# Chain chunks transferred among the last experts, and another order in the first normalization of a fused two-layer kernel

## The chip, the cores and the metric

The kernel runs on all 8 cores of one Trainium2 chip, without talk between them. The time is device microseconds of the slowest core. TensorE multiplies matrices, VectorE (DVE in the rows), ScalarE (ACT) and GpSimd (POOL) work element by element, SyncE (SP) issues the DMA transfers.

## The reference

Two layers on x of shape (4, 256, 256) with a context of shape (4, 256, 64). Cut to what matters here:

```python
x = x + _L0_xattn_ref(ctx, _layernorm(x), Wq, Wk, gamma_raw)   # adjacency from ctx, top 76 of 256 kept
x = x + _L0_ffn_ref(_layernorm(x), router, 16 experts)         # top 4 of 16 experts per token
x = x + _L1_xattn_ref(_layernorm(x), ctx, Wq, Wkv, Wout)       # 16 heads, causal
x = x + _L1_ffn_ref(_layernorm(x), in_gamma, ..., out_beta)    # 4 steps on the last token, then gated broadcast

def _L0_ffn_ref(x, ...):
    logits = x @ router_weight.T + router_bias
    top_val, top_idx = top_k(logits, 4); scores = scatter(softmax(top_val))
    gate, up = split(x @ gate_up_proj[e] + bias[e])
    out = ((clip(up) + 1) * gate * sigmoid(1.702 * gate)) @ down_proj[e] + bias
    return (out * scores).sum(over e)
```

The last feed-forward block runs a chain of small products on the last token of each sequence only, and adds its result to every token.

## The kernel before

Each core does half of one sequence: 128 own tokens, plus the last token of the sequence as an extra column, column 0 (`TC` = 129 columns). Activations lie with features on partitions, in two tiles of 128 (`KT` = 2).

**Stages.** First the adjacency `adj` and the top-76 mask of layer 0 (until about 22 us), then the first normalization and the router (to about 28 us), then the 16 experts (to about 77 us), then attention of layer 1 interleaved with the chain of the last token, then gates and the last normalization.

**First normalization** (lines 414 to 459 on TensorE, 1094 to 1118 on VectorE, 989 to 998 on GpSimd). TensorE adds `adj` to the residual `res0t` in tokens-on-partitions form (`x1t`, lines 419 to 427); before that `warm_rounds(9, 10, 2)` runs two 128x512 matmuls on constants (line 345). VectorE takes statistics of it (`bn_stats`, line 1099), GpSimd raises the variance to the power -1/2 (`x1_power(0)`, line 990), VectorE forms the normalized own tokens `xnt` (line 1111), TensorE transposes them back (line 450), and VectorE and ScalarE copy the halves into `xn` (lines 1115, 815). The last column goes another way: `x1last` (line 1104), its sums on TensorE (line 437), its variance (lines 1107, 1108), `x1_power(1)`, and two columns of `xn` (line 1113). Meanwhile TensorE forms `x1` in two blocks `adjusted(m)` (lines 443 to 445), one ahead of the transposes and one behind. GpSimd also forms the residual `res0` (line 998), which only line 1118 reads. Each engine runs its instructions in the order in which they are written; a wait holds all behind it.

**Experts.** For expert e TensorE runs `gate_up(e)` (line 481, or 478 for the three experts 1 to 3 whose weights are split into two half-precision parts) and then `down(e - 3)` (line 499 or 496). The results g, u, t and h lie in rings of four. VectorE and ScalarE run their part of expert e, and between experts they split the weights of the chain: `chunk(i)` for i = 0 to 12 (`NCHUNK` = 13). ScalarE rounds a chunk of 256 KB to half precision (line 866), VectorE forms the remainder (line 1166) and releases the staging buffer (`chain_lo`). Chunk i is split behind expert 5 + i * 10 // 13, that is at experts 5, 5, 6, 7, 8, 8, 9, 10, 11, 11, 12, 13, 14.

**Transfers.** SyncE issues all of them, into one queue. Its order: small inputs, experts 1 to 3, 0 and 4 to 9, `late` and `rows`, chunks 0 to 3 into the four staging buffers (line 325), expert 10, experts 11 to 15 (line 311; 11 to 13 wait until a split of an early expert, `w_lo`, has freed their place), then chunks 4 to 12 (line 335), each waiting for `chain_lo` of the chunk four before.

## Time and profile before

| | |
|---|---|
| Median of 3 timed runs | 124.0 us (123.96 to 124.2) |
| Profiled execution | 124.28 us |
| Span of its slowest core (core 3) | 122.5 us |
| Spans of all cores | 120.2 to 122.5 us |
| TensorE busy, share of the span | 88% |
| VectorE, ScalarE, GpSimd busy | 72%, 52%, 27% |
| Moved by DMA | 17.69 MB, nearly all of it before 57 us |

The profile shows one execution. A row of a timeline gives the start in us from the first instruction of the core, the duration in us, engine, line, operation and operands, and in brackets how long the engine had been idle and what released it. "L345" is line 345 of the kernel. The duration of a TensorE row reaches to the modelled end of its last matmul. The granted clock is the share of 2.4 GHz that TensorE is given.

### The profile page before, as it was taken

To read this page: it belongs to the slowest core of one execution; us is meant where nothing else is said; L and a number is where in the kernel's file an instruction comes from. 1 tells how busy PE (TensorE), PEld (TensorE's weight loads), DVE (VectorE), ACT (ScalarE), POOL (GpSimd) and SP (SyncE) were. 2 spreads that over 40 slices of the span, in tenths; PEclk is the share of its full clock that TensorE was granted. 3 is DMA by queue.
4 is the path that set the end of the run, shared out by engine and by line. 5 is a ranking of instruction groups with operands and counts; after the bars stand their busy time and mean duration, and the time that the engine had idled before them with its cause. 6 is when DMAs were issued, how large, how long until landed. Compare 5 with 4: busy or idle time off the path is not lost.

```text
span 122.5 us, 3014 instructions; the slowest of 8 cores (120.2 to 122.5 us)
## 1 busy us (share of the span) xinstructions
PE 108.3 (88%) x1146; PEld 87.2 (71%) x1146; DVE 88.1 (72%) x313; ACT 63.5 (52%) x147; POOL 32.8 (27%) x59
## 2 busy tenths in 40 slices
PE   6899999989999998995699999999889999778920
PEld 1367834869989998994699999764266999655600
DVE  0159999877576459963999774677999989777461
ACT  4106882949976787405866567202879842111200
POOL 4012799750732269700000000020001101105310
PEclk9999999999999999999999999999995555555555
DMA  2699999999999999981644000000000000000001
GB/s 63 104 215 296 324 311 315 358 309 365 321 313 336 310 337 337 338 276 41 171 105 157 3 0 0 0 5 0 0 5 0 0 8 0 5 0 5 0 0 43
DMA packets 5216, 17.69 MB, mean 144 GB/s; under 512 B 721, under 2 KB 1169, under 8 KB 5202
## 3 DMA queue, kind: packets, MB, share of 16 engines
q1 hardware_dynamic: 5202, 17.50, 46.4%
q8 instruction: 9, 0.15, 0.4%
q14 instruction: 5, 0.04, 0.1%
HBM read 17.37 MB, written 0.13 MB: 143 GB/s over the span
## 4 chain that ended last, share of the span: by engine, by line
PE 59%; DVE 16%; DMA 9%; issue 8%; POOL 3%; ACT 2%; POOLq 1%; DVEq 0%
PE bank L481 11%; DMA stage<-in_chain 9%; PE bank L345 8%; PE bank L499 8%; DVE mx L1329 4%; PE bank L478 4%; PE bank L618 3%; PE bank L729 2%; PE bank L736 2%; PE bank L376 2%; PE bank L389 2%; PE bank L631 2%; PE bank L392 1%; PE bank L677 1%; DVE chain L1166 1%
## 5 line engine op out<-in xcount | busy, mean ns | idle before, releaser
L481 PE MATMUL bank<-xn,slots 128*128 128x129 f32 x208 | 25.6, 276 | 0.0
L481 PEld LDWEIGHTS bank<-xn,slots 128*128 128x128 f32 x208 | 24.2, 191 | 0.0
L499 PE MATMUL bank<-h,slots 128*128 128x129 f32 x104 | 13.7, 279 | 3.1 <-DVE h L1161 3.1
L829 ACT ACTIVATE g<-bank,gb 128x129 f32<-128x129 f32 x32 | 10.0, 363 | 10.3 <-PE bank L481 9.6
L499 PEld LDWEIGHTS bank<-h,slots 128*128 128x128 f32 x104 | 12.4, 191 | 3.8 <-DVE h L1161 3.8
L1166 DVE SCALAR_TENSOR_TENSOR chain<-stage,chain 128x512 f16<-128x512 f32 x13 | 9.8, 764 | 6.4 <-ACT chain L866 6.3
L345 PE MATMUL bank<-ones 128*128 128x512 f16 x32 | 11.8, 512 | 1.2 <-POOL mhalf L940 1.2
L1145 DVE TENSOR_SCALAR u<-bank,ub 128x129 f32<-128x129 f32 x32 | 9.6, 344 | 2.6 <-PE bank L481 2.5
L958 POOL TENSOR_TENSOR slots<-slots 128x512 f16<-128x512 f32 x9 | 10.2, 1163 | 3.8 <-DVE sc L1135 3.8
L866 ACT ACTIVATE chain<-stage 128x512 f16<-128x512 f32 x13 | 7.8, 616 | 4.2 <-DMA stage<-in_chain 4.2
L1027 POOL TENSOR_TENSOR crstd<-cvar,mhalf 128x1 f32<-128x1 f32 x5 | 2.7, 547 | 25.7 <-DVE cvar L1266 25.7
L1153 DVE SCALAR_TENSOR_TENSOR u<-u,scB 128x258 f32<-128x258 f32 x16 | 8.0, 507 | 0.9 <-ACT scB L859 0.8
L838 ACT ACTIVATE t<-g,limit 128x258 f32<-128x258 f32 x16 | 8.2, 512 | 0.4
L1006 POOL TENSOR_TENSOR rstd<-vare,mhalf 128x2 f32<-128x2 f32 x1 | 0.7, 715 | 28.5 <-DVE vare L1080 28.5
L345 PEld LDWEIGHTS bank<-ones 128*128 128x128 f16 x32 | 3.9, 129 | 5.4 <-issue 3.3
L902 ACT ACTIVATE slots<-bank,nb 128x256 f32<-128x256 f32 x16 | 6.6, 471 | 1.7 <-DVE nb L1330 1.7
L618 PE MATMUL bank<-pack,slots 128*128 128x128 f32 x32 | 7.5, 396 | 0.0
L1161 DVE TENSOR_TENSOR h<-t,u 128x258 f32<-128x258 f32 x16 | 7.4, 465 | 0.0
L1058 DVE MAX8 top<-scB 128x8 f32<-128x256 f32 x18 | 6.8, 422 | 0.0
L1062 DVE MATCH_REPLACE8 scB<-top,scB 128x256 f32<-128x256 f32 x16 | 6.5, 418 | 0.0
L911 ACT ACTIVATE slots<-bank 128x512 f16<-128x512 f32 x8 | 4.6, 592 | 3.1 <-PE bank L618 3.1
L1329 DVE TENSOR_REDUCE mx<-bank 128x2 f32<-128x512 f32 x8 | 5.5, 682 | 0.3 <-PE bank L602 0.3
(287 smaller groups left out, 216.5 us busy)
## 6 DMA issues: line engine op xcount, KB each, us to landing
slots<-in_experts SPq DMA_DIRECT2D x16, 768.0 KB, 18.6
stage<-in_chain SPq DMA_DIRECT2D x13, 256.0 KB, 8.3
pack<-in_pack SPq DMA_DIRECT2D x1, 604.0 KB, 9.0
late<-in_late SPq DMA_DIRECT2D x1, 256.0 KB
xT<-in_xT SPq DMA_DIRECT2D x1, 129.0 KB, 2.3
wkv<-in_wkv SPq DMA_DIRECT2D x1, 128.0 KB, 3.5
xtok<-in_xtok SPq DMA_DIRECT2D x1, 128.0 KB, 8.9
out_x<-slots SPq DMA_DIRECT2D x1, 128.0 KB, 1.7
```

The costliest lines, as they stand in the source:

```text
L345: pe.matmul(b[:, :], ones16[:, :], ones16[:, :].unsqueeze(1).broadcast_to([P, 4, P]), start=True, stop=True)
L481: mm = pe.matmul(o, w32(e, which, kt, m), xn[:, kt, :], start=(kt == 0), stop=(kt == KT - 1))
L499: mm = pe.matmul(o, w32(e, 2, kt, m), h[:, e % RING, kt, :], start=False, stop=(last and m == kt == KT - 1))
L618: mm = pe.transpose(turn_bank(j)[:, c:c + P], pr[:, hd, kt * P:(kt + 1) * P], ident)
L829: act.activation(g[:, e % RING, m, :], bank[e % 2][:, m * TC:(m + 1) * TC], ACT.Relu, scale=-1 / WS if split(e) else -1.0, bias=gb[:, e, m ...
L838: act.activation(t[:, e % RING], g[:, e % RING], ACT.Gelu_apprx_sigmoid, scale=-1.0, bias=limit[:, :]).then_inc(swish_done, 1)
L866: act.activation(chain16[:, 0, c], stage_chunks[:, i % NSTAGE, :], ACT.Copy, scale=WS).then_inc(chain_hi, 1)
L958: ins = pool.tensor_tensor(w[:, WE + at:WE + at + third], split_stage(i)[:, at:at + third], w[:, at:at + third], ALU.subtract)
L1145: dve.tensor_scalar(u[:, e % RING, m, :], bank[2 + e % 2][:, m * TC:(m + 1) * TC], ub1[:, e, m:m + 1], scale * (1 + GLIM), ALU.add, ALU.mi ...
L1153: dve.scalar_tensor_tensor(u[:, e % RING], u[:, e % RING], scale * (1 - GLIM), over(scB[:, e, :]), ALU.max, ALU.mult).then_inc(u_scored, 1)
L1166: dve.scalar_tensor_tensor(chain16[:, 1, c], stage_chunks[:, i % NSTAGE, :], WS, chain16[:, 0, c], ALU.mult, ALU.subtract).then_inc(chain_ ...
L1329: link("dve", dve, dve.tensor_reduce(mx[:, two], pairs(scores_bank(j)[:, :], 2), AXX, ALU.max))
```

## The change

Three places.

1. SyncE issues chunks 4 and 5 ahead of expert 14, and chunk 6 ahead of expert 15; the other chunks follow as before. Their waits for `chain_lo` come along.
2. The experts at which chunks are split are written out in a table. Two entries differ: chunk 6 is split at expert 10 instead of 9, chunk 9 at expert 12 instead of 11.
3. In the first normalization: the two warm-up matmuls ahead of the adjacency are gone; VectorE forms `xnt` before the last column's variance, and copies its half of `xn` before the last column's two columns; these get a semaphore of their own (`xlast_ready`); the router's matmuls take the own tokens first and the last column second; GpSimd forms `res0` before the two powers.

SyncE before. "stage" are the four staging buffers, "slots" the experts' weights; the last six transfers of experts are 10 to 15.

```order
L311 DMA slots<-in_experts 128x1536 x9
L322 DMA late<-in_late 128x512
L323 DMA rows<-in_rows 1x512
L325 DMA stage<-in_chain 128x512 x4
L311 DMA slots<-in_experts 128x1536 x6
L335 DMA stage<-in_chain 128x512 x9
L337 DMA out_x<-slots 128x256
```

SyncE now.

```order
L326 DMA stage<-in_chain 128x512 x4
L312 DMA slots<-in_experts 128x1536 x4
L331 DMA stage<-in_chain 128x512 x2
L312 DMA slots<-in_experts 128x1536
L331 DMA stage<-in_chain 128x512
L312 DMA slots<-in_experts 128x1536
L331 DMA stage<-in_chain 128x512 x6
L343 DMA out_x<-slots 128x256
```

Three chunks have moved in between experts 13 and 15; six are left behind the last expert.

VectorE in the first normalization, before: from the statistics of the own tokens to x1.

```order
L1099 BN_STATS x1stat<-bank6 128x6
L1100 BN_AGGR x1mean<-x1stat 128x2
L1101 TENSOR_SCALAR x1var<-x1mean 128x1
L1104 TENSOR_TENSOR x1last<-last_cen,bank5 128x2
L1107 TENSOR_SCALAR last_var<-bank5 128x1
L1108 TENSOR_SCALAR x1var<-last_var 128x1
L1109 SCALAR_TENSOR_TENSOR last_cen<-bank5,x1last 128x2
L1111 TENSOR_SCALAR xnt<-bank6,x1mean,x1rstd 128x256
L1113 TENSOR_SCALAR xn<-last_cen,x1rstd 128x2
L1115 COPY xn<-bank7 128x128
L1118 TENSOR_TENSOR x1<-bank4,res0 128x258
```

VectorE there now.

```order
L1106 BN_STATS x1stat<-bank6 128x6
L1107 BN_AGGR x1mean<-x1stat 128x2
L1108 TENSOR_SCALAR x1var<-x1mean 128x1
L1111 TENSOR_TENSOR x1last<-last_cen,bank5 128x2
L1113 TENSOR_SCALAR xnt<-bank6,x1mean,x1rstd 128x256
L1116 TENSOR_SCALAR last_var<-bank5 128x1
L1117 TENSOR_SCALAR x1var<-last_var 128x1
L1118 SCALAR_TENSOR_TENSOR last_cen<-bank5,x1last 128x2
L1120 COPY xn<-bank7 128x128
L1122 TENSOR_SCALAR xn<-last_cen,x1rstd 128x2
L1125 TENSOR_TENSOR x1<-bank4,res0 128x258
```

`xnt` has moved up by three instructions, and the two columns of the last token behind the copy.

GpSimd there, before: behind small work for the adjacency the subtractions that split expert 2, the powers, the residual.

```order
L983 TENSOR_SCALAR x0s<-x0s,xmean 128x1
L986 TENSOR_SCALAR scB<-scB,gam 128x257 x2
L958 TENSOR_TENSOR slots<-slots 128x512 x3
L990 TENSOR_TENSOR x1rstd<-x1var,mhalf 128x1 x2
L998 TENSOR_TENSOR res0<-cen,mean0 128x258
```

GpSimd there now.

```order
L990 TENSOR_SCALAR x0s<-x0s,xmean 128x1
L993 TENSOR_SCALAR scB<-scB,gam 128x257 x2
L965 TENSOR_TENSOR slots<-slots 128x512 x3
L1003 TENSOR_TENSOR res0<-cen,mean0 128x258
L997 TENSOR_TENSOR x1rstd<-x1var,mhalf 128x1 x2
```

The residual now follows the subtractions directly.

The diff:

```diff
--- before.py
+++ after.py
@@ -46,7 +46,8 @@
 GROUPS = [range(0, FIRST_SPLIT)] + [range(i, min(NE, i + GROUP)) for i in range(FIRST_SPLIT, NE, GROUP)]
 VW = HD + 1
 PS = 1024.0
-FIRST_CHUNK = 5
+CHUNK_AT = (5, 5, 6, 7, 8, 8, 10, 10, 11, 12, 12, 13, 14)
+CHUNKS_BEFORE = {14: (4, 5), 15: (6,)}
 KEYS_AT = FIRST_SPLIT + NSPLIT + 1
 LAG = 3
 NSTAGE = 4
@@ -235,8 +236,8 @@
         xf_hi, xf_lo, gate_sum, gate_ready, x3b_ready, fin_ready = (sem(n) for n in (
             "xf_hi", "xf_lo", "gate_sum", "gate_ready", "x3b_ready", "fin_ready"))
         rows_ready, xmean_ready = sem("rows_ready"), sem("xmean_ready")
-        in_xtok, x0s_ready, res0t_ready, x1t_mm, x1last_mm, x1last_ready, x1stat_mm, x1var_ready, x1rstd_ready, xnt_ready, xnt_mm = (sem(n) for n in (
-            "in_xtok", "x0s_ready", "res0t_ready", "x1t_mm", "x1last_mm", "x1last_ready", "x1stat_mm", "x1var_ready", "x1rstd_ready", "xnt_ready", "xnt_mm"))
+        in_xtok, x0s_ready, res0t_ready, x1t_mm, x1last_mm, x1last_ready, x1stat_mm, x1var_ready, x1rstd_ready, xnt_ready, xnt_mm, xlast_ready = (sem(n) for n in (
+            "in_xtok", "x0s_ready", "res0t_ready", "x1t_mm", "x1last_mm", "x1last_ready", "x1stat_mm", "x1var_ready", "x1rstd_ready", "xnt_ready", "xnt_mm", "xlast_ready"))
         x1_ready, last_part = sem("x1_ready"), sem("last_part")
 
         steps = {n: [sem(f"{n}_step"), 0] for n in ("dve", "pool")}
@@ -324,15 +325,20 @@
             for i in range(NSTAGE):
                 sp.dma_start(stage_chunks[:, i, :], a["chain"][:, i * CHUNK:(i + 1) * CHUNK]).then_inc(in_chain[i], 16)
             expert(RAW_AT - 1)
+            def next_chunk(i):
+
+                sp.wait_ge(chain_lo, i - NSTAGE + 1)
+                sp.dma_start(stage_chunks[:, i % NSTAGE, :], a["chain"][:, i * CHUNK:(i + 1) * CHUNK]).then_inc(in_chain[i % NSTAGE], 16)
+
             for e in range(RAW_AT, NE):
                 if e < RAW_AT + NSPLIT:
 
                     sp.wait_ge(w_lo, e - RAW_AT + 1)
+                for i in CHUNKS_BEFORE.get(e, ()):
+                    next_chunk(i)
                 expert(e)
-            for i in range(NSTAGE, NCHUNK):
-
-                sp.wait_ge(chain_lo, i - NSTAGE + 1)
-                sp.dma_start(stage_chunks[:, i % NSTAGE, :], a["chain"][:, i * CHUNK:(i + 1) * CHUNK]).then_inc(in_chain[i % NSTAGE], 16)
+            for i in range(CHUNKS_BEFORE[NE - 1][-1] + 1, NCHUNK):
+                next_chunk(i)
             sp.wait_ge(fin_ready, 1)
             sp.dma_start(a["out"], out[:, :]).then_inc(out_done, 16)
             sp.wait_ge(out_done, 16)
@@ -417,9 +423,6 @@
             pe.wait_ge(res0t_ready, 1)
             x1t = bank[6][:, 0:D]
             pe.matmul(x1t, ident, res0t[:, :], start=True, stop=False)
-            warm_rounds(9, 10, 2)
-
-
             pe.wait_ge(adj_ready, 1)
             pe.matmul(x1t, ident, adj[:, 0, 1:1 + D], start=False, stop=False)
             pe.matmul(bank[6][:, 0:P], adj[:, 0, 1:1 + P], ident, start=False, stop=False)
@@ -452,8 +455,11 @@
             adjusted(1).then_inc(x1_mm, 1)
 
 
-            pe.wait_ge(ln_out, 3)
-            for i in range(2):
+            for i in (1, 0):
+                if i == 1:
+                    pe.wait_ge(ln_out, 2)
+                else:
+                    pe.wait_ge(xlast_ready, 1)
                 for kt in range(KT):
                     mm = pe.matmul(bank[6][:, i * NE:(i + 1) * NE], xn[:, kt, i:i + P], rw[:, kt, :], start=(kt == 0), stop=(kt == KT - 1))
             mm.then_inc(logit_mm, 1)
@@ -813,7 +819,8 @@
 
             act.wait_ge(xnt_mm, 1)
             act.activation(xn[:, 1, 1:TC], bank[3][:, 0:P], ACT.Copy).then_inc(ln_out, 1)
-            act.wait_ge(ln_out, 3)
+            act.wait_ge(ln_out, 2)
+            act.wait_ge(xlast_ready, 1)
             act.activation(xh[:, 0], xn[:, :, :], ACT.Copy).then_inc(xhi_ready, 1)
             act.wait_ge(kv_mm, 2)
             act.activation(val[:, :, 0:D], pairs(bank[1][:, :]), ACT.Copy).then_inc(kv_ready, 1)
@@ -879,7 +886,7 @@
                 if split(e - 2):
                     highs(e - 2)
                 for i in range(NCHUNK):
-                    if FIRST_CHUNK + i * (NE - 1 - FIRST_CHUNK) // NCHUNK == e:
+                    if CHUNK_AT[i] == e:
                         chunk(i)
 
 
@@ -991,11 +998,11 @@
 
             for n in range(3):
                 low_third(1, n)
-            x1_power(0)
-            x1_power(1)
             pool.wait_ge(cen0_ready, 1)
             pool.wait_ge(rs0_ready, 1)
             pool.tensor_tensor(res0[:, :, :], cen0[:, :, :], over(mean0[:, :]), ALU.mult).then_inc(res0_ready, 1)
+            x1_power(0)
+            x1_power(1)
 
             pool.wait_ge(sc_ready, 1)
             for n in range(3):
@@ -1102,17 +1109,17 @@
             dve.wait_ge(x1last_mm, 1)
             dve.wait_ge(last_part, 1)
             dve.tensor_tensor(x1last[:, :, 0], last_cen[:, :], bank[5][:, 300:300 + KT], ALU.add).then_inc(x1last_ready, 1)
+            dve.wait_ge(x1rstd_ready, 1)
+            dve.tensor_scalar(xnt[:, :], bank[6][:, 0:D], x1mean[:, 0:1], x1rstd[:, 0:1], ALU.subtract, ALU.mult).then_inc(xnt_ready, 1)
             dve.wait_ge(x1stat_mm, 1)
             last_sum, last_square = bank[5][:, 305:306], bank[5][:, 304:305]
             link("dve", dve, dve.tensor_scalar(last_var[:, :], last_sum, last_sum, last_square, ALU.mult, ALU.subtract))
             dve.tensor_scalar(x1var[:, 1:2], last_var[:, :], -1.0 / D, EPS, ALU.mult, ALU.add).then_inc(x1var_ready, 1)
             link("dve", dve, dve.scalar_tensor_tensor(last_cen[:, :], last_sum.broadcast_to([P, KT]), -D ** -0.5, x1last[:, :, 0], ALU.mult, ALU.add))
-            dve.wait_ge(x1rstd_ready, 1)
-            dve.tensor_scalar(xnt[:, :], bank[6][:, 0:D], x1mean[:, 0:1], x1rstd[:, 0:1], ALU.subtract, ALU.mult).then_inc(xnt_ready, 1)
-            dve.wait_ge(x1rstd_ready, 2)
-            dve.tensor_scalar(xn[:, :, 0], last_cen[:, :], x1rstd[:, 1:2], None, ALU.mult).then_inc(ln_out, 1)
             dve.wait_ge(xnt_mm, 1)
             dve.tensor_copy(xn[:, 0, 1:TC], bank[7][:, 0:P]).then_inc(ln_out, 1)
+            dve.wait_ge(x1rstd_ready, 2)
+            dve.tensor_scalar(xn[:, :, 0], last_cen[:, :], x1rstd[:, 1:2], None, ALU.mult).then_inc(xlast_ready, 1)
             dve.wait_ge(x1_mm, 1)
             dve.wait_ge(res0_ready, 1)
             dve.tensor_tensor(x1[:, :, :], pairs(bank[4][:, 0:KT * TC]), res0[:, :, :], ALU.add).then_inc(x1_ready, 1)
@@ -1195,7 +1202,7 @@
                     for par in range(2):
                         keys_of((e - KEYS_AT - 2) // 2, par)
                 for i in range(NCHUNK):
-                    if FIRST_CHUNK + i * (NE - 1 - FIRST_CHUNK) // NCHUNK == e:
+                    if CHUNK_AT[i] == e:
                         chunk(i)
             dve.wait_ge(acc_mm, NE)
             dve.scalar_tensor_tensor(x2[:, :, :], pairs(bank[4][:, 0:KT * TC]), 1 / WS, x1[:, :, :], ALU.mult, ALU.add).then_inc(ln_x, 1)
```

## Rows read from the trace of the kernel before

**Rows 1.** The cores: span and mean granted TensorE clock of each.
```profile
core 0: 120.2 us, clock 0.885
core 1: 122.1 us, clock 0.861
...
core 3: 122.5 us, clock 0.877
```

**Rows 2.** Chain that ended last, core 3: start us, us, what.
```profile
45.27 11.16 DMA stage<-in_chain
...
62.34 0.89 PE bank L499 x8
...
65.02 0.89 PE bank L499 x8
...
76.73 0.44 DVE x L1201
```

**Rows 3.** Waits of core 3, 40 to 80 us: total, times, longest.
```profile
ACT chain L866 <- DMA stage<-in_chain: 4.2, 1, 4.2
...
PE bank L499 <- DVE h L1161: 3.1, 2, 2.7
```

**Rows 4.** Waits of core 1, 40 to 80 us.
```profile
PE bank L499 <- DVE h L1161: 0.4, 1, 0.4
```

**Rows 5.** Core 1 in a window: busy of each engine, clock, DMA share, GB/s.
```profile
26.70:33.50 6.80, 6.80 (x35) 6.74 (x34) 3.66 (x19) 3.88 (x8) 1.61 (x3) 0.50 1.00 344
```

**Rows 6.** Core 3 in the window of the same work.
```profile
27.40:34.30 6.90, 6.90 (x84) 6.57 (x84) 4.73 (x24) 6.48 (x19) 3.09 (x4) 1.00 1.01 343
```

**Rows 7.** Timeline of TensorE on core 1: start us, us, instruction, idle before.
```profile
26.44 0.54 PE L450 MATMUL bank<-pack,xnt 128*128 128x128 f32 x2 [0.44 <-DVE xnt L1111]
...
77.00 0.71 PE L351 MATMUL bank<-x,onesD 128*128 128x129 f32 x4
```

**Rows 8.** SyncE's issues of experts 13 to 15, and their landing.
```profile
L311 SPq DMA_DIRECT2D slots<-in_experts x3: 327/640/647, 34.7 to 35.8; - x3
...
DMA to landing us min/median/max: 14.4/16.5/20.0
```

**Rows 9.** Timeline of VectorE on core 3: chunks 0 and 1.
```profile
44.53 2.28 DVE L1166 SCALAR_TENSOR_TENSOR chain<-stage,chain 128x512 f16<-128x512 f32 x2 [1.43 <-ACT chain L866]
```

**Rows 10.** Timeline of TensorE on core 3, first normalization.
```profile
22.50 0.59 PE L345 MATMUL bank<-ones 128*128 128x512 f16 x2
22.93 0.60 PE L424 MATMUL bank<-scB,pack 128*128 128x256 f32 x2
...
23.58 0.39 PE L427 MATMUL bank<-pack,scB 128*128 128x128 f32 x2
...
26.83 0.44 PE L450 MATMUL bank<-pack,xnt 128*128 128x128 f32 x2 [0.44 <-DVE xnt L1111]
...
28.64 2.03 PE L481 MATMUL bank<-xn,slots 128*128 128x129 f32 x16
```

**Rows 11.** Timeline of VectorE on core 3, same stretch.
```profile
21.37 0.87 DVE L1068 SCALAR_TENSOR_TENSOR scB<-bank,top,scB 128x257 f32<-128x257 f32 x2
22.37 1.24 DVE L1097 SCALAR_TENSOR_TENSOR last_cen<-cen,mean,scB 128x2 f32<-128x2 f32 x1
24.01 0.43 DVE L1099 BATCH_NORM_STATS2 x1stat<-bank 128x6 f32<-128x256 f32 x1 [0.39 <-PE bank L427]
...
26.23 0.54 DVE L1111 TENSOR_SCALAR xnt<-bank,x1mean,x1rstd 128x256 f32<-128x256 f32 x1
26.79 0.69 DVE L1113 TENSOR_SCALAR xn<-last_cen,x1rstd 128x2 f32<-128x2 f32 x1
```

**Rows 12.** Timeline of GpSimd on core 3, same stretch.
```profile
20.20 3.39 POOL L958 TENSOR_TENSOR slots<-slots 128x512 f16<-128x512 f32 x3
24.92 0.57 POOL L990 TENSOR_TENSOR x1rstd<-x1var,mhalf 128x1 f32<-128x1 f32 x1 [1.33 <-DVE x1var L1101]
...
26.72 0.73 POOL L998 TENSOR_TENSOR res<-cen,mean 128x258 f32<-128x258 f32 x1
```

## Prediction, made before the change was run

> **What bounds the kernel now.** I started with the span of each core, because the time is that of the slowest one. The profiled execution took 124.28 us; core 3, the slowest, spans 122.5, so 1.8 us lie around its span, and the three timed runs have their median at 124.0 [rows 1]. All sums below are made against 124.28, and I expect the median to follow within 0.3.
>
> Second, the chain of waits of core 3. Up to 76.7 us it is nearly all TensorE, expert after expert, with one foreign piece: the transfer of a chain chunk (chunk 4, the first that reuses a staging buffer) takes 11.16 us, from 45.27 to 56.4 [rows 2]. ScalarE had waited 4.2 us when it landed, so since 52.3, and TensorE then waited 2.7 us for h [rows 2, 3]. After that TensorE runs without a gap, an expert every 2.68 us (62.34, 65.02 and on), until VectorE forms x2 at 76.73 [rows 2]. The wait of 4.2 on ScalarE became 2.7 on TensorE: the ring of expert buffers absorbs 1.5 us.
>
> Third, the same waits on core 1. It has none for the chunk; its TensorE waits 0.4 us in all among the experts [rows 4]. Yet it ends within 0.4 us of core 3 [rows 1]. The windows say why: from 26.7 to 33.5 core 1 has a granted clock of 0.50, which is the 1.2 GHz level, while core 3 keeps 1.00 (2.4 GHz) through the same work [rows 5, 6]. Cores 4 and 5 read like core 1, whose row stands for the three; the other five have no such stretch between 20 and 75 us. So there are two kinds of slow core: those that wait for the chunk, and those that lost the clock and reach experts so late that the chunk is there. From the matmuls of line 450 to the start of the next stage (line 351) core 1 takes 77.00 - 26.44 = 50.6 us; core 3 takes 77.2 (x2 at 76.73 and its 0.44) - 26.83 = 50.4 with the wait of 2.7, so 47.7 without. A lost clock costs 2.9 us [rows 7, 10]. From line 351 to the end core 1 needs 45.1 us and core 3 45.3, whatever came before, so what is saved ahead of it comes out at the end.
>
> **Part 1, the chunk transfers.** Before, experts 13, 14 and 15 were issued from 34.7 to 35.8 us and took 14.4, 16.5 and 20.0 us to land: about 49.1, 51.6 and 55.8 [rows 8]. The queue was full of work to that point, and chunk 4, issued at 45.27, came behind expert 15: 56.4. Now SyncE holds expert 14 back until VectorE has finished chunks 0 and 1. That is at 46.8 (44.53 + 2.28) [rows 9]. The queue still has expert 13 to deliver until 49.1, so it doesn't run empty. Chunk 4 follows directly. Expert 14 needed 51.6 - 49.1 = 2.5 us for 768 KB, a chunk of 256 KB thus 0.8: chunk 4 lands at about 49.9, chunk 5 at 50.8. ScalarE wants chunk 4 at 52.3, or 51.3 after the gain of part 2, and may have it 1.5 us later for free. So the whole 2.7 us go, with about 3 us to spare.
>
> What waits now instead is queued behind SyncE's waits: expert 14 lands at about 53.3, chunk 6 at 54, expert 15 at 56.6 or, if each wait costs a bubble, a microsecond later. TensorE takes up expert 14 at 68.6 and expert 15 at 71.3 in the trace of before (line 481, two and one steps of 2.68 ahead of the last), 65 and 67.7 after a gain of 3.6. Eleven microseconds of room: cost nothing. Chunk 7 comes behind expert 15 at about 57.5; ScalarE asks for it at its tenth expert, near 56.5 to 57.5, with the same 1.5 us of tolerance: nothing, at the outside 0.5.
>
> **Part 2, two splits one expert later** (6 from expert 9 to 10, 9 from 11 to 12). The same 13 pairs of instructions run. A split costs VectorE 0.69 us and ScalarE 0.61; with two splits VectorE needs 0.6 + 0.4 + 0.4 + 1.4 = 2.8 us in an expert of 2.68, and has done so at experts 8 and 11 already without a wait on TensorE. Zero, between -0.2 and +0.2.
>
> **Part 3, the first normalization.** Core 3: VectorE has the adjacency at 22.24 (21.37 + 0.87), but TensorE runs two warm-up matmuls from 22.50 to 22.93 and only then transposes it; the last of these starts at 23.58 [rows 10, 11]. Without the warm-ups it starts at 23.15 and ends at 23.54. VectorE, however, is in a two-column operation (line 1097) that lasts 1.24 us, until 23.61, exactly when GpSimd's three subtractions end (20.20 + 3.39 = 23.59) [rows 11, 12]. So the statistics start at 23.65 instead of 24.01: 0.36 gained, not 0.43. GpSimd's power then starts at 24.56 instead of 24.92 and gives its result at 25.13. Before, VectorE stood at the last column's variance at that time and formed xnt only at 26.23; now xnt is next in its order and starts at 25.15, ending 25.7. TensorE's block ahead of it ends, as modelled, at 26.83 - 0.44 = 26.39 now and 0.36 earlier then; such modelled ends lap over the next start by 0.16 (22.50 + 0.59 against 22.93), so line 450 can follow from 25.87, and I take 25.9 instead of 26.83: **0.93 us gained**, and everything behind them, 1.81 us to the first expert at 28.64, is packed work [rows 10].
>
> Does the last column become late? Its variance is read after xnt (26.1), the power takes 0.57, its two columns are out by 27.0. The router's matmuls for it start at 28.64 - 0.93 - 0.43 = 27.3: 0.3 of room. If GpSimd or VectorE is slower by more than that, it comes off the gain one for one; bound 0 to 0.4. GpSimd's product for the residual (0.73) moves ahead of the powers. It runs from 23.6 to 24.35 and the power isn't wanted before 24.56. In its old place it blocked VectorE: the two-column write of line 1113 took 0.69 us while it ran (26.72 to 27.45) [rows 11, 12]; that goes too, but lies in the 0.93 already.
>
> One rule bears on this. The row shows two columns taking 1.24 us until GpSimd's chain ends. The Trainium skill, "SBUF — State Buffer", section "SBUF: two separate sides", says that the port pair which VectorE and GpSimd share is held for a whole instruction by whoever starts first. By it the moved product could catch the pair ahead of line 1097.
>
> **Sum.** 124.28 - 2.7 - 0.93 = 120.65, said as **120.7 us**. It also has to hold for the others: core 0, of those that kept their clock, has 120.2 now and at most 120.2 - 0.93 = 119.3 then, against 122.5 - 3.63 = 118.9 of core 3 [rows 1]. Cores 1, 4 and 5 have no chunk wait to lose; they get there only if they keep their clock.
>
> **Rivals.** (a) *A core still loses its clock.* What TensorE did before it fell, on cores 1, 4 and 5: the one- and two-column matmuls of lines 431 to 437, then 0.44 us of idleness ahead of line 450 [rows 7]. Core 3 shows the same 0.44 and kept its clock [rows 6, 10]; so it is close. For it: two warm-up matmuls are gone. Against it: they stood 4 us ahead of the fall, and the change closes the idle gap itself and packs 0.93 us more work into the stretch. [...] Price: such a core ends at 122.1 - 0.93 = 121.2, and the time is 124.28 - (122.5 - 121.2) = 123.0. Chance 0.22: one of eight cores is enough.
> (b) *GpSimd's product gets in ahead of line 1097.* Then the statistics start at 24.37, xnt at 25.87 and line 450 at 26.47; 0.36 instead of 0.93 is gained: 121.2. Against it: line 1097 waits already when the subtractions end. Chance 0.08.
> (c) *The chunk isn't earlier*, because the queue is longer than I read it. Up to 52.8 it is free; each microsecond later costs one. All of it lost gives 123.35. Chance 0.04.
> (d) *Slower.* The clock, which on core 3 rises at about 20.6 us during the warm-ups, falls or stays low for longer on the slowest core, in the normalization and among the experts. Core 1 prices 6.8 us of the low level at 2.9 us. The gain of 3.6 is eaten from 8.5 us of it on; two such stretches give 120.65 + 5.8 = 126.5. No core of the profile has more than one between 20 and 75 us. Chance 0.05.
>
> **How the numbers follow.** The forecast has 0.61, the rivals 0.22, 0.08, 0.04 and 0.05. The likeliest case alone is 120.0 to 121.3: down by the small wait on line 499 that is left in the 3.1 beside the 2.7, and by as much again for the part 2 bound; up by core 0's 0.4, or by the 0.4 of the last column. For 8 in 10 the range must take in (a): 119.9 to 123.2. Faster by over 0.2% (about the least that timing can tell from no change, 0.25 us) in every case but (d) and a piece of (a) and (c): 0.91; within it 0.04; slower 0.05.
>
> **What would show it.** Right: no wait of ScalarE for a chunk by DMA on any core; chunk 4 lands near 50; line 450's matmuls start at 25.7 to 26.1 and the first expert near 27.7; line 351's stage starts near 73.6 on the slowest core; 45.2 us follow. Wrong: a granted clock of 0.50 between 20 and 40 us on some core, with its line 351 at 76; line 1097's two columns reaching 24.3; TensorE waiting at the router for the last column, or at experts 14 and 15 for a DMA.

## The result, and the profile after

The changed kernel took 120.76 us, the median of 4 runs (120.68 to 121.36), against 124.01 (123.96 to 124.2) for the kernel before beside it: a ratio of 0.974, interval 0.970 to 0.978. Forecast were 120.7, and 119.9 to 123.2 as the range. The profiled execution took 120.75 us and its slowest core spans 119.0, so again 1.8 us lie around the span. Ratios and their intervals leave out executions in which one half of the chip ran over 1% longer than the other at a lower clock, or which took over 1.5% more than the fastest; medians and counts of cores take in every execution.

First the view of the cores, after. It answers to [rows 1]:

```profile
core 0: 118.7 us, clock 0.873
core 1: 118.6 us, clock 0.873
core 2: 118.0 us, clock 0.867
core 3: 118.6 us, clock 0.873
core 4: 119.0 us, clock 0.889
core 5: 118.7 us, clock 0.872
core 6: 118.4 us, clock 0.884
core 7: 118.2 us, clock 0.886
```

Before, the cores lay between 120.2 and 122.5. Now they are within 1.0 us of one another: both kinds of slow core are gone, the one that waited for the chunk and the three that had lost the clock.

The windows of core 4, now the slowest. The columns are the window, its length, the busy time of PE, PEld, DVE, ACT and POOL with their instructions, the granted clock, the DMA share and GB/s. They answer to [rows 5, 6]:

```profile
20.80:27.00 6.20, 6.19 (x46) 5.15 (x45) 4.68 (x17) 4.85 (x8) 4.26 (x6) 1.00 1.00 336
27.00:34.00 7.00, 6.73 (x82) 6.21 (x82) 4.83 (x21) 6.44 (x18) 3.39 (x3) 1.00 0.98 344
```

The granted clock is 1.00 (2.4 GHz) through the normalization and the first experts. In the second window TensorE does 82 matmuls in 7.0 us, where core 1 before, at 0.50, did 35 in 6.8 [rows 5].

TensorE's timeline of the same core (start, us, instruction, in brackets the idle time before it with its releaser); [rows 10] are before:

```profile
22.57 0.60 PE L427 MATMUL bank<-scB,pack 128*128 128x256 f32 x2
...
23.23 0.39 PE L430 MATMUL bank<-pack,scB 128*128 128x128 f32 x2
...
25.64 0.39 PE L448 MATMUL bank<-scB,pack 128*128 128x129 f32 x2
25.87 0.38 PE L453 MATMUL bank<-pack,xnt 128*128 128x128 f32 x2
...
26.76 1.01 PE L464 MATMUL bank<-pack,xn 128*128 128x16 f32 x8
27.62 2.03 PE L487 MATMUL bank<-xn,slots 128*128 128x129 f32 x16
...
73.55 0.71 PE L357 MATMUL bank<-x,onesD 128*128 128x129 f32 x4
```

Line 453 is line 450 of before, 487 is 481, and 357 is 351. Line 453 has no bracket: the 0.44 us of idleness ahead of it is gone, here and on the other seven cores. On the slowest core of each profile it starts at 25.87 instead of 26.83, the first expert at 27.62, and the stage behind the experts at 73.55. From there the rest takes 119.0 - 73.55 = 45.4 us.

VectorE there, and in a second fence GpSimd; [rows 11] and [rows 12] are before:

```profile
22.38 0.88 DVE L1104 SCALAR_TENSOR_TENSOR last_cen<-cen,mean,scB 128x2 f32<-128x2 f32 x1
23.65 0.43 DVE L1106 BATCH_NORM_STATS2 x1stat<-bank 128x6 f32<-128x256 f32 x1 [0.39 <-PE bank L430]
...
25.18 0.54 DVE L1113 TENSOR_SCALAR xnt<-bank,x1mean,x1rstd 128x256 f32<-128x256 f32 x1 [0.58 <-POOL x1rstd L997]
...
26.77 0.23 DVE L1122 TENSOR_SCALAR xn<-last_cen,x1rstd 128x2 f32<-128x2 f32 x1
```

```profile
19.85 3.39 POOL L965 TENSOR_TENSOR slots<-slots 128x512 f16<-128x512 f32 x3
23.20 0.73 POOL L1003 TENSOR_TENSOR res<-cen,mean 128x258 f32<-128x258 f32 x1
24.57 0.57 POOL L997 TENSOR_TENSOR x1rstd<-x1var,mhalf 128x1 f32<-128x1 f32 x1 [0.63 <-DVE x1var L1108]
26.18 0.55 POOL L997 TENSOR_TENSOR x1rstd<-x1var,mhalf 128x1 f32<-128x1 f32 x1 [1.04 <-DVE x1var L1117]
```

Line 1104 (1097 of before) ends at 23.26, at the end of GpSimd's subtractions (23.24), and the moved product runs from 23.20 to 23.93 without holding it up. The write of two columns takes 0.23 us where it took 0.69 before [rows 11].

Last, SyncE's queue on core 4; [rows 8] are before:

```profile
44.57 1.89 SPq L331 DMA_DIRECT2D stage<-in_chain  x2
46.51 0.43 SPq L312 DMA_DIRECT2D slots<-in_experts  x1
48.76 0.33 SPq L331 DMA_DIRECT2D stage<-in_chain  x1
49.13 0.43 SPq L312 DMA_DIRECT2D slots<-in_experts  x1
```

The three chunks land after 3.5, 3.9 and 6.0 us, the two experts after 7.5 and 7.7. So chunk 4, issued at 44.57, is there at 48.1, where it took 11.16 us and came at 56.4 before [rows 2].

### The profile page after: what moved, and what is told of

It is laid out like the page before. It is cut to its first block, busy times and chain, and to the rows that moved or that the text cites. A ratio compares the mean times of both kernels' runs of the same rounds, so it can differ in the third digit from the quotient of the medians.

```text
span 119.0 us, 3011 instructions; the slowest of 8 cores (118.0 to 119.0 us)
## 1 busy us (share of the span) xinstructions
PE 106.6 (90%) x1144; PEld 86.2 (72%) x1144; DVE 87.9 (74%) x313; ACT 63.2 (53%) x147; POOL 32.9 (28%) x59
## 4 chain that ended last, share of the span: by engine, by line
PE 59%; DVE 17%; issue 10%; ACT 6%; POOL 4%; POOLq 1%; DVEq 0%; ACTq 0%
PE bank L487 14%; PE bank L505 10%; PE bank L351 8%; DVE mx L1336 4%; PE bank L624 3%; PE bank L735 2%; PE bank L742 2%; PE bank L382 2%; PE bank L395 2%; PE bank L637 2%; PE bank L398 1%; PE bank L683 1%; ACT g L836 1%; PE bank L484 1%; DVE nb L1337 1%
## 5 line engine op out<-in xcount | busy, mean ns | idle before, releaser
L351 PE MATMUL bank<-ones 128*128 128x512 f16 x30 | 11.2, 521 | 1.2 <-POOL mhalf L947 1.2
L624 PE MATMUL bank<-pack,slots 128*128 128x128 f32 x32 | 6.6, 353 | 0.5 <-ACT slots L909 0.5
```

Of the source, the lines that this page charges most:

```text
L351: pe.matmul(b[:, :], ones16[:, :], ones16[:, :].unsqueeze(1).broadcast_to([P, 4, P]), start=True, stop=True)
L624: mm = pe.transpose(turn_bank(j)[:, c:c + P], pr[:, hd, kt * P:(kt + 1) * P], ident)
```

## The experiments

Each edit is given against the changed kernel. The counts below are of cores with a span above 121.5 us. Nearly all of them have a mean clock of 0.86, as core 1 had before [rows 1], so they are read as cores that lost their clock in the same place; exceptions on which something rests are named. A core can lose its clock for a shorter time, or earlier, and stay under 121.5, so the count isn't of every loss. The runs were made on three chips: 1 to 4 on the first, 5, 7, 8 and 10 on the second, 6, 9, 11 and 12 on the third, each time beside the kernel before.

**1. The transfers alone, parts 1 and 2 on the old normalization.** The normalization's three engines as before the change, the two warm-ups included; here the lines that matter.

```diff
@@ PE, SyncE and the table as in the changed kernel
+            warm_rounds(9, 10, 2)
@@ PE, the router
-            for i in (1, 0):
...
+            pe.wait_ge(ln_out, 3)
+            for i in range(2):
@@ GpSimd
+            x1_power(0)
+            x1_power(1)
...
-            x1_power(0)
-            x1_power(1)
@@ VectorE: xnt and the last column's two columns back to their old places
-            dve.tensor_scalar(xnt[:, :], bank[6][:, 0:D], x1mean[:, 0:1], x1rstd[:, 0:1], ALU.subtract, ALU.mult).then_inc(xnt_ready, 1)
...
+            dve.tensor_scalar(xnt[:, :], bank[6][:, 0:D], x1mean[:, 0:1], x1rstd[:, 0:1], ALU.subtract, ALU.mult).then_inc(xnt_ready, 1)
```

> The kernel before with the new order of transfers and the new table of splits, and the old first normalization. Theory A (two kinds of slow core): the wait for chunk 4 is gone on every core, but some core still falls to a granted clock of 0.50 between 26 and 34 us and ends near 122.1, so the time is about 123.8, within 0.3% of before. Theory B (the gains simply add, the chunk was the whole bound): 124.0 - 2.7 = 121.3. Both: no TensorE wait on line 499's kind over 0.5 us.

124.13 us (124.0 to 124.27, 12 runs) against 123.97 (123.79 to 124.5, 17 runs): ratio 1.002, interval 1.001 to 1.003. The transfers do what they were said to do: TensorE waits 0.4 us in all for h on every core. And nothing is gained. In each of the 12 executions at least one core shows a span above 121.5 us, 40 of 96 cores in all; so do 31 of 136 of the kernel before, again at least one in each of its 17 executions. (On the second and third chip the kernel before has 27 of 88 and 26 of 88 such cores, and three of its 22 executions have none: they took 122.76, 123.21 and 121.82 us.) The rows of two cores of the profiled execution, one with 122.1 and one with 118.6 us:

```profile
core 0 of [0, 1, 2, 3, 4, 5, 6, 7], span 122.1 us
core 0: us, PE busy (x) PEld busy (x) DVE busy (x) ACT busy (x) POOL busy (x), PEclk, DMA share, GB/s
19.80:26.60 6.80, 6.35 (x41) 4.69 (x39) 5.44 (x19) 4.57 (x7) 4.78 (x7) 1.00 1.00 337
26.60:33.40 6.80, 6.80 (x34) 6.74 (x34) 3.77 (x19) 3.87 (x8) 1.62 (x3) 0.51 1.01 345
...
core 1 of [0, 1, 2, 3, 4, 5, 6, 7], span 118.6 us
...
19.80:26.60 6.80, 6.35 (x43) 4.88 (x42) 5.80 (x19) 4.63 (x8) 5.14 (x7) 1.00 1.00 337
26.60:33.40 6.80, 6.80 (x84) 6.47 (x83) 4.62 (x24) 6.38 (x18) 2.99 (x4) 1.00 0.98 348
```

They do the same work up to 26.6; then core 0 is granted 0.51 and does 34 matmuls where core 1 does 84. What follows: in the execution that was profiled before, the wait for the chunk was one bound and the lost clock the other, 0.3 us lower; and the lost clock is there in nearly every execution. Why 40 of 96 cores lost it here and 31 of 136 before, with the same normalization, stays open.

**2. The normalization alone, part 3 on the old transfers and table.**

```diff
-CHUNK_AT = (5, 5, 6, 7, 8, 8, 10, 10, 11, 12, 12, 13, 14)
+CHUNK_AT = (5, 5, 6, 7, 8, 8, 9, 10, 11, 11, 12, 13, 14)
...
-                for i in CHUNKS_BEFORE.get(e, ()):
-                    next_chunk(i)
                 expert(e)
-            for i in range(CHUNKS_BEFORE[NE - 1][-1] + 1, NCHUNK):
-                next_chunk(i)
+            for i in range(NSTAGE, NCHUNK):
+                sp.wait_ge(chain_lo, i - NSTAGE + 1)
+                sp.dma_start(stage_chunks[:, i % NSTAGE, :], a["chain"][:, i * CHUNK:(i + 1) * CHUNK]).then_inc(in_chain[i % NSTAGE], 16)
```

> The kernel before with the new first normalization alone; transfers and table of splits as before. Theory A (chunk 4 lands when the queue lets it, whatever the engines do): line 450's matmuls start 0.9 us earlier and no core loses its clock, but on the slowest core chunk 4 still lands near 56.4, TensorE's wait grows from 2.7 to 3.6, and the time is 123.6 to 124.1, the same as before within noise. Theory B (the gains add): TensorE's wait stays 2.7 and the time is 124.0 - 0.9 = 123.1.

123.52 us, in two groups: three runs at 121.67 to 122.43 and three at 124.61 to 124.86. The ratio, which rests on the three lower runs, is 0.984 (0.982 to 0.987). Now 3 of 48 cores lie above 121.5, and 3 of 6 executions have none: the clock is mostly kept, and the chunk is late again. Core 7 of the profiled execution (124.77 us, span 123.0) shows more. Its waits (total, times, longest), and then its windows:

```profile
ACT chain L868 <- DMA stage<-in_chain: 3.9, 1, 3.9
...
PE bank L500 <- DVE h L1163: 2.8, 2, 2.4
```

```profile
40.00:55.00 15.00, 14.57 (x138) 14.00 (x136) 10.97 (x22) 8.19 (x21) 7.87 (x7) 1.00 0.91 300
55.00:58.70 3.70, 1.30 (x12) 1.11 (x11) 2.39 (x6) 2.98 (x8) 0.00 (x0) 1.00 0.16 35
58.70:62.20 3.50, 3.50 (x17) 3.50 (x18) 3.09 (x9) 1.38 (x4) 0.00 (x0) 0.51 0.59 202
```

After 2.4 us of waiting for h, TensorE works on at 0.51 for 3.5 us. Here the wait comes first and the clock falls behind it. It needn't: core 3 before waited 2.7 us in the same place [rows 3] and kept its clock. Core 5 of this execution lost its clock without a gap ahead of the transposes, and for a shorter time; it spans 120.2 us:

```profile
20.60:24.90 4.30, 3.73 (x25) 2.96 (x24) 3.49 (x11) 3.67 (x4) 3.90 (x5) 1.00 1.00 333
24.90:28.30 3.40, 3.40 (x19) 3.40 (x17) 1.59 (x7) 1.54 (x4) 0.55 (x1) 0.50 0.99 333
```

The chain of waits of core 7 has the transfer in it as before [rows 2]:

```profile
44.79 10.84 DMA stage<-in_chain
```

The chunk is issued at 44.79 and lands at 55.63, where core 3 before had 45.27 and 56.43. Everything is 0.5 to 0.8 us earlier, and the wait is nearly what it was: 3.9 for 4.2 on ScalarE, 2.4 for 2.7 on TensorE. The two other cores above 121.5 us (122.8 and 123.1, mean clocks 0.853 and 0.852) were not profiled; that they lost the clock in the same way isn't shown.

**3. The old table of splits in the changed kernel** (the `CHUNK_AT` line above, alone).

> The changed kernel with the old table of splits (chunk 6 at expert 9, chunk 9 at expert 11). Theory A (part 2 is worth nothing): 120.8, within 0.2 of the changed kernel. Theory B (chunk 6, which landed at 54.7 us, is asked for at about 54 at expert 9 and holds up ScalarE for more than the 1.5 us of tolerance on a core whose queue is slow): up to 0.5 more, 121.3.

120.86 us (120.6 to 121.36, 5 runs), ratio 0.976 (0.974 to 0.978). ScalarE waits up to 1.9 us for chunks, in two waits of which the longest is 1.2; TensorE waits 0.4 for h as with the new table; none of 40 cores above 121.5. Part 2 is worth nothing that this can measure.

**4. The two warm-ups back in the changed kernel** (`+ warm_rounds(9, 10, 2)` ahead of the wait for the adjacency).

> The changed kernel with the two warm-up matmuls ahead of the adjacency put back. Theory A (they delay the statistics by what the two-column operation doesn't cover, 0.36 us, and don't matter for the clock): 121.1, line 453's matmuls 0.3 to 0.4 later, no core at 0.50 between 22 and 80 us. Theory B (they hold the clock): a clearer margin but the same time. Theory C (the idle gap they open ahead of the transposes is enough to lose the clock on some core): 123.0.

121.28 us (121.09 to 121.34, 4 runs), ratio 0.979 (0.977 to 0.980); none of 32 cores above 121.5. The transposes of xnt on core 4:

```profile
26.39 0.38 PE L454 MATMUL bank<-pack,xnt 128*128 128x128 f32 x2
```

No idle time ahead of them, as in the changed kernel, but 0.52 us later (26.39 for 25.87). Of these, 0.43 are the two warm-ups (22.67 to 23.10 on this core); the other 0.1 stands ahead of them, in line 425, which starts at 22.24 for 22.14. So the warm-ups cost 0.4 to 0.5 us. With the gap closed they aren't needed for the clock.

**5. xnt behind the last column's variance again, the rest as changed.** This brings the idle gap back, and with it the transposes start later.

```diff
-            dve.wait_ge(x1rstd_ready, 1)
-            dve.tensor_scalar(xnt[:, :], bank[6][:, 0:D], x1mean[:, 0:1], x1rstd[:, 0:1], ALU.subtract, ALU.mult).then_inc(xnt_ready, 1)
...
+            dve.wait_ge(x1rstd_ready, 1)
+            dve.tensor_scalar(xnt[:, :], bank[6][:, 0:D], x1mean[:, 0:1], x1rstd[:, 0:1], ALU.subtract, ALU.mult).then_inc(xnt_ready, 1)
```

> The changed kernel, but VectorE forms xnt behind the last column's variance again, as before; the warm-up matmuls stay away. Theory A (the order of VectorE, by closing TensorE's idle gap ahead of the transposes, is what keeps the clock): an idle gap of some 0.4 us is back, line 453's matmuls start near 26.4, a quarter or more of the cores fall to 0.50 there and span about 121.8, and the time is 123.5. Theory B (the order is worth only its own time): 120.8 + 0.6 = 121.4, and no core over 120.5.

123.48 us (121.43 to 123.81, 7 runs). Two executions without such a core took 121.43 and 121.57; the five with one took 123.44 to 123.81: 8 of 56 cores, at 121.6 to 121.9 us and a mean clock of 0.86, fewer than the quarter that was expected. No ratio is given: only two executions are without such a core, and the kernel before scattered on that chip (122.76 to 125.55). None of the eight was profiled; the profile is of the 121.57 execution, where all cores have the gap and all kept their clock. Its core 6:

```profile
25.87 0.39 PE L448 MATMUL bank<-scB,pack 128*128 128x129 f32 x2
26.69 0.44 PE L453 MATMUL bank<-pack,xnt 128*128 128x128 f32 x2 [0.44 <-DVE xnt L1118]
```

**6. Experiment 5 with two matmuls in the gap.**

```diff
@@ PE, ahead of the wait for xnt, on top of experiment 5
+            keep_warm(2, bank[2])
```

> The kernel of the run before (xnt behind the last column's variance, no warm-ups ahead of the adjacency), with two 128x512 matmuls on constants in the idle gap ahead of the transposes, where TensorE waits for xnt anyway. Theory A (the idle 0.44 us is what costs the clock): no core over 121.5, against 8 of 56 in that run, and 121.4. Theory B (the narrow matmuls, or the work being later, cost it): some core over 121.5 in most executions, 123.5.

121.09 us (120.85 to 121.25, 6 runs), none of 48 cores above 121.5. Core 5:

```profile
25.86 0.39 PE L448 MATMUL bank<-scB,pack 128*128 128x129 f32 x2
26.09 0.59 PE L351 MATMUL bank<-ones 128*128 128x512 f16 x2
26.69 0.44 PE L454 MATMUL bank<-pack,xnt 128*128 128x128 f32 x2
```

xnt's transposes start at 26.69 as in experiment 5; the difference is that TensorE isn't idle ahead of them. So with the gap filled, starting late does no harm, and it is the 0.44 us of idleness that raises the risk to 8 of 56. The two ran on different chips, but these are alike in this: the kernel before has 27 of 88 cores above 121.5 on the one and 26 of 88 on the other. And on the chip of experiment 5 the versions without the gap (7, 8 and 10) have 1 of 144. Whether the one- and two-column matmuls ahead of the gap play a part wasn't varied. Filling the gap gives 2.4 us back in the median (123.48 to 121.09). Closing it by reordering, as the change does, also brings the transposes forward.

**7. GpSimd's product behind the powers again** (the two `x1_power` calls ahead of the product, the rest as changed).

> The changed kernel with GpSimd's residual behind the two powers again. Theory A (it blocks VectorE's two columns of the last token while it runs, and the router waits for them): they end near 27.4 instead of 27.0, the router's second half 0.2 to 0.3 later, 121.1. Theory B (there is room for it): 120.8.

121.27 us (120.78 to 121.75, 6 runs), ratio 0.980 (0.975 to 0.985); none of 48 cores above 121.5. Core 1, the three engines:

```profile
26.90 0.73 POOL L1005 TENSOR_TENSOR res<-cen,mean 128x258 f32<-128x258 f32 x1
26.96 0.56 PE L464 MATMUL bank<-pack,xn 128*128 128x16 f32 x4
26.97 0.68 DVE L1122 TENSOR_SCALAR xn<-last_cen,x1rstd 128x2 f32<-128x2 f32 x1
27.71 0.62 PE L464 MATMUL bank<-pack,xn 128*128 128x16 f32 x4 [0.18 <-DVE xn L1122]
```

The product starts at 26.90, the two columns at 26.97 last until it is done (27.65 for 27.63), and the router's second four matmuls wait. In the kernel before the same overlap [rows 11, 12] cost TensorE nothing, since the write stood ahead of the copy and the router's matmuls came later; with the write behind the copy it does. From line 453 to line 357 core 1 takes 48.04 us where the changed kernel's core 1 takes 47.67: 0.4 us (the changed kernel wasn't run on that chip). The Trainium skill, "SBUF — State Buffer", section "SBUF: two separate sides", says that the port pair shared by VectorE and GpSimd is held for a whole instruction; these rows agree, 0.68 us against 0.23 when the product is out of the way.

**8 and 9. Two chunks ahead of the last experts instead of three** (chunk 6 behind expert 15), tried twice.

```diff
-CHUNKS_BEFORE = {14: (4, 5), 15: (6,)}
+CHUNKS_BEFORE = {14: (4, 5), 15: ()}
...
-            for i in range(CHUNKS_BEFORE[NE - 1][-1] + 1, NCHUNK):
+            for i in range(6, NCHUNK):
```

> The changed kernel with only chunks 4 and 5 transferred ahead of expert 14; chunk 6 goes behind expert 15. Theory A (chunk 6 is asked for at about 57 and may come 1.5 us later; it lands near 57.3 and chunk 7 near 58.2): 120.8, the same. Theory B (the third chunk is needed ahead): ScalarE waits over 1.5 us, TensorE 0.3 or more, 121.2 to 121.5.

121.69 us (120.98 to 123.41, 6 runs), ratio 0.981 (0.974 to 0.987). On core 3 ScalarE waits 1.7 us and TensorE 0.9 in all, 0.5 more than elsewhere; one of 48 cores lies above 121.5. Since that chip scattered, it was run again beside the changed kernel:

> Chunk 6 behind expert 15, beside the changed kernel on the same chip. Theory A (no need for it ahead): the same as the changed kernel within 0.2. Theory B (on a core whose queue is slow, as core 3 of the profile before with ScalarE waiting 1.7 us and TensorE 0.5 more): 0.3 to 0.8 slower.

120.87 us (120.46 to 122.84, 6 runs), as the changed kernel there (experiment 12). So the third chunk ahead of the last expert isn't needed there; on the second chip the waits of core 3 were those of theory B, and the changed kernel wasn't run beside it.

**10 and 11. Fewer warm-ups at the start of the stretch**, a try for a faster version, also twice.

```diff
-            warm_rounds(7, 9, 3)
+            warm_rounds(7, 9, 2)
```

> The changed kernel with two instead of three warm-up matmuls in each of the two rounds ahead of the residual (six become four). Theory A (they stand on the path: the product with the residual may start when ScalarE has it, near 21.9): statistics up to 0.3 us earlier, bounded by the two-column operation that ends near 23.3, so 120.5. Theory B (fewer of them cost the clock on some core): 123. Theory C (VectorE's two-column operation is the bound already): 120.8.

121.06 us (120.75 to 122.54, 6 runs), ratio 0.980 (0.973 to 0.987).

> Four instead of six warm-up matmuls ahead of the residual, beside the changed kernel on the same chip. In the earlier run one core started its transposes at 25.79 after its clock fell at 24.85. Theory A (a little time, no risk): 0.1 to 0.3 faster than the changed kernel. Theory B (what it saves is lost again on cores that lose the clock for 3.4 us): the same or 0.2 slower.

120.87 us (120.53 to 122.63, 6 runs), with two executions at 122.6, each with one core at 120.8 us and a mean clock of 0.83. No gain.

**12. The changed kernel again.**

> The changed kernel itself, on the chip of these four runs, for comparison: spans of all cores between 117.5 and 119.7, no core at 121.5 or more, 120.8 to 121.3.

120.82 us (120.28 to 122.5, 6 runs), against 124.01 for the kernel before; none of 48 cores above 121.5. One execution took 122.5, with a core of 120.7 us and a mean clock of 0.83. No version beat the changed kernel.

The changes side by side (us, and cores above 121.5 us):

| | time | such cores |
|---|---|---|
| before (beside 1 to 4) | 123.97 | 31 of 136 |
| transfers alone (1) | 124.13 | 40 of 96 |
| normalization alone (2) | 121.7 to 122.4, or 124.6 to 124.9 | 3 of 48 |
| changed (12) | 120.82 | 0 of 48 |
| changed, gap back (5) | 121.4 to 121.6, or 123.4 to 123.8 | 8 of 56 |
| gap back, and filled (6) | 121.09 | 0 of 48 |

## Why the prediction was right, and where it was wrong

**The time.** 120.7 forecast, 120.76 measured; the sum of 120.65 against 120.75 in the profiled execution. Part of this closeness is luck, as the next paragraph shows.

**The step that failed is the sum.** "124.28 - 2.7 - 0.93" is made on core 3 alone, and for core 3 it holds: 122.5 - 2.7 - 0.93 = 118.9, measured 118.6. But the time is that of the slowest core, and three others came within 0.3 to 0.4 us of core 3's span for another reason. The right sum is a maximum over kinds of core. One that waits: 118.9. One that lost its clock: 122.1 - 0.93 = 121.2, or 118.3 if the clock is kept (2.9 less). The time falls to 120.7 only if the second falls too. The prediction says so behind its sum (cores 1, 4 and 5 "get there only if they keep their clock"), but gives it no term: it is a condition there, with a chance.

The runs show how large the missing term is. Part 1 alone gives nothing (1.002), part 3 alone 2.3 us at best and in half of the executions none, both together 3.2. Of the kernel before, 36 of 39 executions have a core above 121.5. Leave these cores out, and the slowest of the others spans 120.1 us in the median on the first and on the third chip, and never over 121.0 in 28 executions; with the 1.8 around the span that is 121.9, and the one execution there without such a core took 121.82. The same reading gives 119.7 for experiment 1, 120.3 for experiment 2, and 119.1 for experiment 3 and for the changed kernel. By this estimate keeping the clock is worth 124.0 - 121.9 = 2.1 us, and all the rest of parts 1 and 3 together 1.0 to 1.1, of which part 1 alone has 0.4 and part 3 alone none. The 2.7 us of core 3 were right for that core in that execution, and hardly ever what held the kernel up: only on the second chip do three more cores (121.6, 123.4 and 123.7 us at a mean clock of 0.88 or more) look like it. The forecast put 2.7 on the chunk and nothing on the clock; the two nearly cancel.

A smaller slip: "core 0, of those that kept their clock, has 120.2" passes over cores 6 and 7, with 120.5 and 120.8 and the clock at 1.00 from 18 to 75 us. They ended at 118.4 and 118.2.

**Rival (a), a core still loses its clock.** It didn't come: on all 8 cores of the profile the granted clock is 1.00 from 22 to 75 us, and none of 48 cores in experiment 12 lies above 121.5. The reason given against it, that the change closes the idle gap itself, is what the runs bear out: gap back, 8 of 56 cores (5); gap filled, none of 48 (6). The reason given for it, the missing warm-ups, is not: with them and without them the clock is kept once the gap is closed (4), and with the gap there are more losses beside the warm-ups (experiment 1, the kernel before) than without (5). The Trainium skill, "TensorE: Matmul & The Clock Gate", section "Why this matters for your kernels", advises against idle gaps between bursts of matmuls, but means much longer ones than this. That 0.44 us is enough on some cores is what these runs show. A lost clock was priced at 2.9 us. In experiment 1, core 0 takes 77.00 - 26.46 = 50.5 us from the transposes to the next stage and core 1 73.48 - 26.08 = 47.4: 3.1.

**Part 1.** The chunk's wait went, as said. Chunk 4 came at 48.1, not 49.9: expert 13, ahead of it in the queue, was issued at 33.7 and landed after 13.7 us, at 47.4 instead of 49.1, and chunk 4 followed 0.7 us behind it (forecast 0.8). SyncE refilled the queue with expert 14 at 46.51, so it ran thin: the GB/s in the slices of the profile after fall from 318 to 224 and 180 between 44.6 and 50.6 us. "It doesn't run empty" held narrowly, and the thin stretch cost nothing, since expert 14 came at 54.2 (forecast 53.3), expert 15 at 56.6 (56.6), chunk 6 at 54.7 (54) and chunk 7 at 57.3 (57.5), and TensorE takes up expert 14 at 64.76 and 15 at 67.44, some 10 us later.

The sign "no wait of ScalarE for a chunk on any core" failed. On core 1, in ScalarE's timeline:

```profile
58.53 0.63 ACT L873 ACTIVATE chain<-stage 128x512 f16<-128x512 f32 x1 [1.11 <-DMA stage<-in_chain]
```

That is chunk 7, 1.1 us late, the longest wait on any core (core 2 has 1.2 in two waits). It stays under the 1.5 us that the ring of buffers absorbs, and TensorE's wait for h is 0.4 everywhere. Experiment 3 has single waits up to 1.2 with the same 0.4, and one wait of 1.7 in experiment 8 cost TensorE 0.5.

**Part 2.** Zero, as said (3).

**Part 3.** The steps came out in order and size: statistics at 23.65 (forecast 23.65), xnt at 25.18 (25.15), its transposes at 25.87 (25.9), the last two columns out at 27.0 (27.0), the first expert at 27.62 (27.7), the next stage at 73.55 (73.6). The two pieces of the 0.93 came out too: the warm-ups, forecast at 0.36, are 0.4 to 0.5 (4); the order of xnt, forecast at the other 0.57, is 0.82 in experiment 5 (26.69 for 25.87), of which 0.2 stands ahead of it (line 425 at 22.36 for 22.14), so 0.6. The product's place was mis-stated: its 0.69 was said to lie in the 0.93 already, but the 0.4 of experiment 7 arises at the router, behind the transposes, and only because the two-column write has moved. It is the 0 to 0.4 that the prediction had set aside for a late last column. Rival (b) didn't come: line 1104 ran to 23.26 although GpSimd's next instruction was queued. Rival (c) shows nowhere in the changed kernel's runs. Of (d) there is a trace: one execution of experiment 12 took 122.5 us with a core at a mean clock of 0.83, still faster than before.

## What to carry to other kernels

Before savings are added up on the slowest core, sort all cores (and, where there are any, several executions) by what bounds them: if two kinds end within half a microsecond of each other, the time is a maximum, each edit alone may measure as nothing, and only both together pay. One profiled execution doesn't show which kind usually ends last. Where TensorE has a short idle gap, bring forward what it waits for, or fill the gap; in the kernel before, whose cores have a gap of 0.44 us, about one in four (84 of 312) ended some 3 us later than the others, and with eight cores that is nearly every execution. And a transfer's late landing is only as bad as what the buffers behind it can't absorb: a wait of 1.2 us on ScalarE cost nothing here, one of 3.9 cost TensorE 2.4.

## What the runs showed of the hardware that was not expected

- With an idle gap of 0.44 us ahead of the transposes some cores have a granted clock of 0.51 instead of 1.00 (the two levels, 1.2 and 2.4 GHz) for the 6.8 us behind it. Counted by spans above 121.5 us, they are 84 of 312 before, 8 of 56 in experiment 5, none of 48 with the gap filled. Why the same code with the same gap keeps the clock on one core and loses it on another isn't settled, nor why experiment 5 has fewer than before.
- The gap isn't the only way to lose it. Core 5 in experiment 2, and core 3 in experiment 10, fell to 0.50 from 24.9 to 28.3 us without one; their idle time in the 4.3 us ahead of the fall was 0.6 to 0.7 us.
- A wait of 2.4 us among the experts was followed by 3.5 us at 0.51 as well, on core 7 in experiment 2, in a place where core 3 of the profile of before waited 2.7 us and kept it.
- The changed kernel has a weak spot left: one of its 6 executions in experiment 12 had a core of 120.7 us at a mean clock of 0.83 and took 122.5. Such a core stands in 6 of the 49 executions of the changed kernel and of experiments 3, 4 and 7 to 12, and they took 122.5 to 122.9. Only one was profiled, core 7 in experiment 11. It was granted 1.00 from 18.3 us and 0.50 from 25.2, where its transposes start:

```profile
18.30:25.10 6.80, 5.45 (x33) 3.91 (x33) 5.08 (x17) 4.58 (x7) 6.03 (x9) 1.00 1.00 338
25.20:31.90 6.70, 6.67 (x31) 6.67 (x32) 3.87 (x22) 3.87 (x8) 1.24 (x2) 0.50 1.01 343
```

```profile
25.23 0.69 PE L453 MATMUL bank<-pack,xnt 128*128 128x128 f32 x2 [0.69 <-DVE xnt L1113]
```

Ahead of the fall TensorE had 1.35 us of idle time in this window (6.80 - 5.45), and 0.69 of it directly ahead of the transposes: on this core the gap is back, though xnt is early in VectorE's order. Core 4 in experiment 8 had the same 0.69 and kept its clock. Filling it there wasn't tried, and whether the other five cores had it isn't shown.
- A transfer of 256 KB took 11.16 us behind experts 14 and 15 [rows 2, 8] and 3.5 us behind the rest of expert 13: its place in the queue sets the landing, hardly its size.
